# Moving the first layer norm's last operation from VectorE to ScalarE in a Mamba and mixture-of-experts layer

## The edit

The normalisation `(x - mean) * rstd` of a chunk becomes `rstd * x + shift` with `shift = -mean * rstd`. GpSimd computes the shift (128x1) behind rstd; ScalarE applies scale and shift in one activation, behind the two exponentials of its step; VectorE's operation is taken out.

```diff
@@ carve
         rstd = carve(NC)
+        shift = carve(NC)
@@ gpsimd, step
                     wait(pool, q_r, 4 * c + 4)
                     pool.tensor_scalar(rstd[:, c:c + 1], mv[:, c, 1:2], EPS, None, ALU.add).then_inc(q_rstd, 1)
-                    wait(pool, q_rstd, 2 * c + 1)
+                    wait(pool, q_rstd, 3 * c + 1)
                     pool.tensor_tensor(rstd[:, c:c + 1], rstd[:, c:c + 1], half_neg[:, 0:1], ALU.pow
+                                       ).then_inc(q_rstd, 1)
+                    wait(pool, q_rstd, 3 * c + 2)
+                    pool.tensor_scalar(shift[:, c:c + 1], mv[:, c, 0:1], rstd[:, c:c + 1], -1.0, ALU.mult, ALU.mult
                                        ).then_inc(q_rstd, 1)
@@ scalar, step
                     for n in range(2):
                         wait(act, q_seg, 2 * c + n + 1)
                         act.activation(bank[5 + n][:, :], bank[5 + n][:, :], ACT.Exp).then_inc(q_exp, 1)
+                c, p = t - 5, 1 - par
+                if on(c):
+
+                    wait(act, q_rstd, 3 * c + 3)
+                    act.activation(u_res[p], u_res[p], ACT.Identity, bias=shift[:, c:c + 1],
+                                   scale=rstd[:, c:c + 1]).then_inc(q_x1, 1)
                 c, p = t - 1, 1 - par
@@ vector, step
                 if on(t):
                     taps(t, par, 0)
-                c, p = t - 5, 1 - par
-                if on(c):
-
-                    wait(dve, q_rstd, 2 * c + 2)
-                    dve.tensor_scalar(u_res[p], u_res[p], mv[:, c, 0:1], rstd[:, c:c + 1], ALU.subtract,
-                                      ALU.mult).then_inc(q_x1, 1)
                 c, p = t - 1, 1 - par
```

## What the kernel has to compute

```python
def _layernorm(x, axis=-1, eps=1e-05):
    m = jnp.mean(x, axis=axis, keepdims=True)
    v = jnp.var(x, axis=axis, keepdims=True)
    return (x - m) / jnp.sqrt(v + eps)
...
    x = L0_attn_u                                  # (2, 2048, 256), fp32
    x = _layernorm(x + _L0_attn_ref(x, ...))       # this result is x1
    x = _layernorm(x + _L0_ffn_ref(x, ...))        # router, softmax, top 1 of 8 experts, 256 -> 1024 -> 256
```

## Baseline

| what | value |
|---|---|
| median of 3 runs | 785.97 us |
| profiled execution | 787.44 us, its span 785.6 us |
| busy share of the span: PE, DVE, ACT, POOL | 91%, 68%, 53%, 55% |
| the same from 200 to 300 us, in us of 100 | 99.75, 97.13, 79.38, 78.58 |
| granted TensorE clock from 200 to 300 us | 1.00 |

### One profiled run, no edit

The page is one execution under the profiler, slowest core; times in us unless marked ns, Lnnn a source line. Parts: engine busy times, 40 slices in busy tenths (PEclk is TensorE's granted clock), DMA queues, the critical chain, the costliest instruction groups (busy, mean ns, idle before and its releaser), DMA issues. The chain is left out here.

```text
span 785.6 us, 15102 instructions
## 1 busy us (share of the span) xinstructions
PE 711.9 (91%) x5124; PEld 587.4 (75%) x5124; DVE 531.7 (68%) x1428; ACT 414.9 (53%) x957; POOL 430.7 (55%) x471
## 2 busy tenths in 40 slices
PE   5977899999999999999999225999999999999993
PEld 4865677777777777777775224999999999999992
DVE  1276999999999999999997485344444444444441
ACT  1238778877877877787784100434333333433330
POOL 0014787787787778778776126144445444444422
PEclk9979999999999999999999755999999999999997
DMA  8209300000001300020000811011111111111100
GB/s 260 84 1 319 110 15 28 15 28 29 21 21 30 129 19 28 28 75 23 28 21 28 301 55 41 14 40 32 35 41 34 33 40 41 30 40 36 35 2 0
DMA packets 30669, 42.97 MB, mean 55 GB/s; under 512 B 4638, under 2 KB 25762, under 8 KB 30467
## 3 DMA queue, kind: packets, MB, share of 16 engines
q1 hardware_dynamic: 16354, 15.92, 6.3%
q10 hardware_dynamic: 10496, 16.78, 6.2%
q0 software_dynamic: 3744, 9.31, 3.9%
HBM read 33.61 MB, written 9.31 MB: 55 GB/s over the span
## 5 line engine op out<-in xcount | busy, mean ns | idle before, releaser
L939 DVE SCALAR_TENSOR_TENSOR arena<-bank,arena 128x128 f32<-128x128 f32 x576 | 154.4, 343 | 13.0 <-ACT arena L749 11.3
L419 POOL TENSOR_TENSOR one_pass<-arena 128x1024 fp32r<-128x1024 f32 x64 | 120.0, 1894 | 54.1 <-ACT arena L763 54.1
L700 PE MATMUL bank<-arena 128*128 128x128 f32 x1248 | 148.5, 277 | 0.3 <-issue 0.3
L700 PEld LDWEIGHTS bank<-arena 128*128 128x128 f32 x1248 | 145.2, 195 | 0.7 <-issue 0.6
L712 PE MATMUL bank<-arena 128*128 x624 | 141.0, 379 | 0.0
L865 ACT ACTIVATE arena<-bank,arena 128x128 f32<-128x128 f32 x312 | 89.2, 369 | 85.3 <-PE bank L700 85.3
L712 PEld LDWEIGHTS bank<-arena 128*128 128x128 f32 x624 | 115.6, 190 | 14.1
L525 PEld LDWEIGHTS bank<-arena 128*128 128x128 f32 x768 | 94.8, 196 | 17.8 <-issue 14.5
L525 PE MATMUL bank<-arena 128*128 128x131 f32 x768 | 95.8, 282 | 2.8 <-DVE arena L939 2.8
L1142 DVE TENSOR_TENSOR arena<-bank,arena 128x256 f32<-128x256 f32 x39 | 16.6, 425 | 117.2 <-PE bank L712 117.2
L480 POOL TENSOR_SCALAR arena<-arena 128x1 f32<-128x1 f32 x39 | 8.9, 229 | 138.9 <-DVE arena L1151 138.9
(11 more groups left out here) (170 smaller groups left out, 1204.7 us busy)
## 6 DMA issues: line engine op xcount, KB each, us to landing
arena<-in_L_ffn_W ACTq DMA_DIRECT2D x16, 1024.0 KB, 7.7
arena<-in_L_attn_u SPq DMA_DIRECT2D x16, 256.0 KB, 6.0
arena<-in_L_attn_u SPq DMA_DIRECT2D x32, 128.0 KB, 2.1
x_rows<-arena SPq DMA_DIRECT2D x32, 128.0 KB, 1.7
arena<-in_L_attn_in_proj_w SPq DMA_DIRECT2D x1, 1280.0 KB, 10.9
arena<-in_L_ffn_b SPq DMA_DIRECT2D x1, 1024.0 KB, 4.6
arena<-x_rows,arena POOLq DMA_INDIRECT x39, 3.4
out<-arena POOLq DMA_INDIRECT x39, 2.5
```

The source lines that it names most:

```text
L419: pool.tensor_tensor(ub[part], heads(values_, c, P), masks[:, M_LE, :].unsqueeze(1) .broadcast_to([P, NH, P]), ALU.mult).then_inc(q_ub, 1)
L700: mm = pe.matmul(bank[(1, 6)[p] + m // 4][:, (m % 4) * P:(m % 4 + 1) * P], w1_cur[p][:, k, m * P:(m + 1) * P], xgT[p][:, k, :], start=(k = ...
L939: dve.scalar_tensor_tensor(out=cv[p][:, m, :], in0=conv_in(m, k, P), scalar=cw_sb[:, m, k:k + 1], in1=cv[p][:, m, :], op0=ALU.mult, op1=AL ...
```

## Measured

The kernel needs nearly the same time, 0.37% less.

The kernel after takes 783.05 us in the median of 16 runs (780.67 to 785.87), the kernel before 785.9 us in 16 runs. The ratio is 0.9963, with a 95% interval of 0.9951 to 0.9974: 2.9 us less, between 2.0 and 3.9.

The account below looks back on a forecast made before the run. The prediction took TensorE to set the pace in the middle of the first stage; minus 5.5 us in the steps plus 0.8 at the stage's end gave about 4.7 us less, 781.3 us, range 777.5 to 785.3.

Parts of the forecast that it names:

- its own gap: Middle of the first stage: TensorE's wait for xdt before state product L657, collectable at 0.15 to 0.22 us a step.
- the predicted 5.5 us: First stage: TensorE's collected gap over some 31 steps, 4.5 to 6.8 us, entered in the sum as minus 5.5.
- The rest of the 0.41 us: VectorE's chain between the tap halves: of L949's 0.41 us, what TensorE cannot collect becomes VectorE idle time.
- GpSimd comes 0.4 us later, inside its slack: GpSimd's next work, L409, waits 2.1 us at most for ScalarE's copy and comes 0.4 us later, inside that slack.
- The shift costs 0.3 us: GpSimd's shift after L441, mid-stage: estimated 0.3 us, so ScalarE, about 0.41 us behind its exponentials, should not wait.
- The loop from ScalarE over GpSimd back to ScalarE: New loop from ScalarE's copy, about 10.9 us; past 11.4 us the kernel ends near 789 us; slower 0.10.
- At the end of the stage the kernel loses 0.8 us: Chain that ended last: normalisation stands there twice, GpSimd's extra operation adding about 0.4 us each time, plus 0.8.

## Afterwards

### Why the prediction was right in its direction and too large in its size

The kernel became 2.9 us faster (2.0 to 3.9). The main cause of the gain: TensorE stood 0.17 us a step above the shortest step that its own work allows, because it waited for VectorE's operation xdt, which must have read a bank before TensorE's state product may overwrite it. Relieving VectorE closes that wait. With x1's normalisation left out altogether the step is 11.33 us, against 11.50 before, and of all the distances between TensorE's groups only the two about the state product shrink (from the transposes to it 0.55 to 0.44 us, from it to the convolution 0.91 to 0.87). The change itself took the step to 11.41 us, half of the way, and 308.19 us for 27 steps instead of 310.41: 2.2 us, inside the interval of the measured gain.

- *TensorE sets the pace and can collect only its own gap, 0.15 to 0.22 us a step.* The size was right: with x1's normalisation left out, with it placed later on ScalarE, and with GpSimd's decay of the state computed a chunk ahead, the step is 11.33 us each time, 0.17 under the kernel before. The 0.22 us was luck: it is the hand-over from xdt to the state product, about 0.21 us in every step in which TensorE waits, also where it waits 0.6 us. What the prediction did not see is why the gap is so small. TensorE, ScalarE and VectorE hand work on in a loop that takes two steps; x1's normalisation was 0.34 us of it, and half of that reached the step: the step before is half of 10.03 us of TensorE, 4.56 of ScalarE, 7.26 of VectorE and 1.15 up to the next convolution. Full relief was worth 4.6 us in 27 steps, so the predicted 5.5 us was somewhat high from the start.
- *The rest of the 0.41 us becomes idle time of VectorE.* This is the step that failed. It became part of a longer instruction: VectorE's sum y + xD, which reads two operands from SBUF, went from 0.68 to 1.21 us, because it now begins while GpSimd's decay of the state is running and ends 0.55 us after it. VectorE was busy 99.21 us of 100, with one operation less, and no longer waited anywhere in its step. With the decay moved to another place of GpSimd's step, y + xD was 0.68 us again and the step 11.33 us. With TensorE's work cut by 0.86 us a step (half of one product left out), the step shortened by only 0.08 us while the stretch remained, and by 0.5 us when the decay was moved as well: the stretched operation is a second limit, a hair from TensorE's. The Trainium skill, page "SBUF — State Buffer", section "Who interferes with whom", says that a VectorE instruction with two SBUF inputs contends with a GpSimd instruction that reads SBUF, by an exclusive lock, and that the order of issue decides which of the two is blocked. The trace agrees: y + xD ends 0.55 us behind the decay wherever in the decay it began, and in the first step of the kernel before, where y + xD began 0.07 us ahead, it took 0.69 us and the decay 1.52 instead of 1.04. What the chip does inside was not tried here.
- *GpSimd comes 0.4 us later, inside its slack, so it costs nothing.* The slack was there (GpSimd still idles 1.7 us for ScalarE's copy), but lateness cost something by another way than a semaphore: it moved the decay onto y + xD. ScalarE's operation was also longer than the 0.41 us I took over from VectorE: 0.62 us. With the normalisation moved to a place where ScalarE is idle, y + xD fell from 1.21 to 0.86 us and the step to 11.33 us.
- *The shift costs 0.3 us and ScalarE does not wait for it in the middle of the stage.* It took 0.26 us and was ready 0.4 to 0.5 us ahead. The loop from ScalarE over GpSimd back to ScalarE, my way to a slower kernel, did not close.
- *At the end of the stage the kernel loses 0.8 us, since GpSimd's extra operation stands in the last chain twice.* That way did grow, from rstd to the start of routing from 0.55 to 1.10 us. But the end of the stage lost nothing in sum, for reasons that I had not seen. In the step without convolution the stretched y + xD lets TensorE wait 1.61 us instead of 1.08; its granted clock falls to 0.50 for some 3 us, and that step is 1.85 us longer. Then the store of x1 goes out ahead of the last experts' weights instead of behind them, takes 2.04 instead of 5.37 us, and the way to routing is 1.83 us shorter. With the normalisation later on ScalarE the store fell behind the weights again (5.32 us), and the 2.4 us gained in the steps were lost there. That the order of issue makes the store slow was seen in all of these kernels and not tried by itself.

Sum: predicted 5.5 us less in the steps and 0.8 more at the end; the traces show 2.2 less in the steps and 0.0 at the end (0.4 more in a second profile). The direction and the mechanism on TensorE were right; the size of the step term was off, for the most part by the stretch (2.4 us in 27 steps). That the time came out inside the range, close to the forecast, owes something to luck at the end of the stage. For the times of the kernel after and of the kernels with a step of 11.33 us and all of TensorE's work the intervals overlap, so that the 0.08 us of the stretch rest on the traces, where the steps of each kernel agree among themselves, and not on the medians.

### What to carry to other kernels

Taking an operation off an engine shifts everything behind it in that engine's order, and what it then runs beside is part of the price. Before counting freed time as idle time, lay the operations with two SBUF operands that follow on VectorE against GpSimd's schedule, on the new times of both engines: a collision shows as a longer instruction, not as a wait. And at the end of a stage look at the order in which DMAs are issued: in these traces a store on which a load depends was 3 us faster ahead of bulk loads than behind them, though no run tried the order by itself.

### What the runs showed that was not expected

- The busy share of an engine can rise when it loses work: VectorE went from 97.13 to 99.21 us of 100, and the increase lies in one instruction (0.68 to 1.21 us).
- ScalarE needed 0.62 us for scale and shift on 128x256 fp32 in SBUF, where VectorE's subtract and multiply took 0.41 us.
- A longer wait of TensorE came with a cost larger than itself: in the step without convolution it waited 1.61 us instead of 1.08, the granted clock fell from 1.00 to 0.50 (that the wait made it fall is not shown), four matmuls of 1.88 us took 2.62, and the step lost 1.33 us beside the 0.53 us of waiting.
- One 128 KB store took 2.0 to 2.3 us issued 0.66 us ahead of the expert weights, and 5.32 to 5.37 us issued 0.4 to 0.5 us behind the first of them.
- A loop of three engines spanned two steps, so that cutting 0.86 us of TensorE's work from it, with the stretch gone, shortened the step by 0.43 us.
